# A vision tower on eight cores: the stage ahead of its main loop is rearranged

## The chip, the cores and the metric

The kernel runs on the 8 cores of one Trainium2 chip. Each core has TensorE (PE, with its weight loads as PEld), VectorE (DVE), ScalarE (ACT), GpSimd (POOL) and SyncE (SP), which run their own instruction streams and meet at semaphores. Transfers are issued here from SyncE's and ScalarE's queues. The metric is the device time of the slowest core, in microseconds; the time before is 232.87 us, the median of 3 runs (232.78 to 232.98).

## The reference, cut to what matters

Four images of 224 x 224 are cut into patches of 4 x 4, embedded into 128 numbers each, and sent through one gated delta attention layer and one feed-forward layer that is mixed from eight task vectors. What matters here is the start:

```python
emb = einsum('blk,ek->ble', patches, W) + b              # 3136 patches of 48 pixels, and a class token
h   = concat([cls, emb])                                 # 3137 tokens of 128
x   = layernorm(h)                                       # (h - mean) / sqrt(var + eps)
q_c, k_c, v_c = (dwconv_causal(x @ W_.T + b_, taps_) for each)   # 4 taps along the tokens
q, k, v = l2norm(silu(q_c)), l2norm(silu(k_c)), silu(v_c)
alpha, beta, gate = sigmoid(x @ Wa.T + ba), sigmoid(x @ Wb.T + bb), silu(x @ Wg.T + bg)
for each token t: state = alpha_t * (state - beta_t * (state @ k_t) k_t^T) + beta_t * v_t k_t^T;  o_t = state @ q_t
h = h + (norm(o) * gate) @ Wo.T + bo
h = h + feed_forward(layernorm(h))
```

## The kernel before

Two cores share an image: both run the whole attention over its 25 chunks of 128 tokens, and each does the feed-forward layer for its half. The attention loop takes two chunks to a step (G = 2), 13 steps (STEPS), and runs each step through seven stages. In turn t of the loop the stages work on steps e = t, f = t - 1, i = t - 2, and so on down to m = t - 6. The order of the work on each engine is written out by hand in a function body(e, f, i, jj, c, h, m), and every hand-over has a semaphore of its own.

The layer norm and the projections are folded. A chunk's pixels, two rows of ones and a constant row lie in xt, in partitions 64 to 114; partitions 0 to 63 of xt are zero, so that a product over 115 rows can be used. TensorE multiplies xt by We (L1419) into embed_bank; VectorE takes the statistics (L902, L910), GpSimd makes the reciprocal deviation rstd1 (L693, L698), TensorE transposes rstd1 so that it lies along the columns (L1338), and VectorE multiplies the pixels by it into xs (L967). ScalarE copies xs a second time, one column shifted, into partitions 0 to 50 (L474). Keys, values, queries and gates are then products of xs with the folded weights SA and SB (gates L1370, keys and values L1256 and L1257, queries L1304 and L1305).

The folded weights are made once, ahead of the loop or in its first turn (e == 0):
- SyncE issues, in this order: We (once We is cleared), the four tap tables cwA and cwB and the row cbs (once cbs is cleared), the output bias bo_rows, the weights nat, nw_col, gfc_bc, the later parts of xt, and all that the feed-forward layer needs. ScalarE issues the first part of xt, the projections rhs_all, their biases and the second part of xt.
- VectorE clears some twenty tiles (L753 to L770), then waits on the semaphore `zeroed`, writes rows of ones, and subtracts the mean from We into Wc (center_weights, L779 to L783). After the statistics of step 0 it copies the transposed Wc (fold_weights, L787), adds bo_rows to the embedding (L924), and multiplies the folded projections by the taps (fold_taps, L794 to L801), all of it ahead of L967. Behind L967 come output_weights and sub_masks (L805 to L819).
- TensorE runs eight products to warm up (L1146), then L1419, the transpose of Wc (L1152), and the folded projections: keys and values, then queries, into bank 5, gates and the two scalars into bank 6 (L1156 to L1163).
- ScalarE copies the gate part into SA (folded_parts, L428) ahead of L474.
- GpSimd makes masks, waits on `zeroed`, clears the zero rows of xt for steps 1 to 12 in three pieces (L644), and goes on to the loop.

Behind L1370 the first turn goes on: GpSimd's power L676, VectorE's L1039 and L1046 make the decay factors ab, TensorE transposes them (L1392), and VectorE scans them (L1070).

Of the kernel before, what the change touches and what calls it, by code (L numbers as in the profile page):

```python
# [62 lines left out]
X_PARTS = (0, 1, 2, 6, STEPS)  # L63
STAGES = 7
# [4 lines left out]
WARM_UP = 8  # L69
# [23 lines left out]
def vit_tower(nc, x, pick, embed, projections, biases, taps_kvq, norm_w, WoT, bo, gfc1_wT, gfc1_b, gfc2_wT, gfc2_b,  # L93
              W1, b1, W2, b2, ln_g, ln_b, tv_W1, tv_b1, tv_W2, tv_b2, tv_ln_g, tv_ln_b, out):
    ctx = ExitStack()
    with ctx:
# [204 lines left out]
        def at(b, w=C):  # L301
# [3 lines left out]
            folded pro_dve We_zero x_zero masks32_zero masks32_set ones_set xs_ones  # L305
# [12 lines left out]
         folded, pro_dve, We_zero, x_zero, masks32_zero, masks32_set, ones_set, xs_ones, h0_ps, h0_kept, stats1_done, mv1_ready, var1e_ready, rstd1_ready,  # L318
# [16 lines left out]
        def x_columns(i):  # L335
            return slice(X_PARTS[i] * G * C, min(X_PARTS[i + 1] * G, CHUNKS) * C)

# [72 lines left out]
        def _(act):  # L410
# [42 lines left out]
            def body(e, f, i, jj, c, h, m):  # L453
# [151 lines left out]
        def _(pool):  # L605
# [11 lines left out]
            pool.wait_ge(zeroed, 1)  # L617
# [23 lines left out]
            def body(e, f, i, jj, c, h, m):  # L641
                if e == 0:
                    for part in range(1, len(X_PARTS) - 1):
                        nc.gpsimd.memset(xt[0:HALF_ROWS, x_columns(part)], 0.0).then_inc(x_zero, 1)  # L644
# [63 lines left out]
                if e == 0:  # L708
                    level_masks()
                if on(jj):  # L710
# [41 lines left out]
        def _(dve):  # L752
            nc.vector.memset(We[:, :], 0.0).then_inc(We_zero, 1)  # L753
            nc.vector.memset(xt[0:HALF_ROWS, x_columns(0)], 0.0).then_inc(x_zero, 1)
            nc.vector.memset(cbs[:, :], 0.0).then_inc(We_zero, 1)
            nc.vector.memset(g_T[:, :], 1.0).then_inc(g_T_set, 1)
            nc.vector.memset(merge_w[:, 0, :], LN_MERGE)
            nc.vector.memset(merge_w[0:1, 1, :], 1.0 - NE * LN_MERGE).then_inc(merge_set, 1)
            for t in (Wc, WcT, state, logit, kn2, top_ones):
                nc.vector.memset(t[:, :], 0.0)  # L760
            nc.vector.memset(N6[:, :, :], 0.0)
            nc.vector.memset(SA[64:128, 256:386], 0.0)
            for t in xs:
                nc.vector.memset(t[:, :], 0.0)
            for t in X:
                nc.vector.memset(t[:, :, :], 0.0)
            nc.vector.memset(ssk[:, :], 1.0)
            nc.vector.memset(ssq[:, :], 1.0)
            nc.vector.memset(so2[:, :], 1.0)
            nc.vector.memset(Y[:, :, :], 0.0).then_inc(zeroed, 1)  # L770
            dve.wait_ge(zeroed, 1)
# [3 lines left out]
            ins.then_inc(xs_ones, 1)  # L775

# [13 lines left out]
            def fold_taps():  # L790
                dve.wait_ge(fold_ps, 1)
                dve.wait_ge(taps_in, 16 * len(conv_taps))
                kv, q = bank[5][:, 0:256], bank[5][:, 256:384]
# [3 lines left out]
                nc.vector.tensor_tensor(SA[:, 0:256], cbs[:, 0:256], SA[:, 0:256], ALU.add).then_inc(folded, 1)  # L797
                nc.vector.tensor_tensor(SA[:, 386:514], cwA[:, 256:384], q, ALU.mult).then_inc(pro_dve, 1)
# [4 lines left out]
            def output_weights():  # L803
# [3 lines left out]
                for t in Xd:  # L807
                    nc.vector.tensor_copy(t[:, :, :], ident32[:, :].unsqueeze(1).broadcast_to([D, G, SUB]))
                dve.wait_ge(w_in, W_IN)
# [84 lines left out]
            def body(e, f, i, jj, c, h, m):  # L894
# [246 lines left out]
        def _(pe):  # L1141
# [7 lines left out]
            def transpose_weights():  # L1149
# [3 lines left out]

            def fold_weights():
                pe.wait_ge(proj_in, 16 * len(projection))
                mm(bank[5][:, 0:256], onehot2[:, :], bias_row[:, 0:256], start=True, stop=False)  # L1156
                pe.wait_ge(WcT_ready, 1)
                mm(bank[5][:, 0:256], WcT[:, :], rhs_all[:, 0:256], start=False, stop=True)
                mm(bank[5][:, 256:384], onehot2[:, :], bias_row[:, 384:512], start=True, stop=False)
                mm(bank[5][:, 256:384], WcT[:, :], rhs_all[:, 384:512], start=False, stop=True).then_inc(fold_ps, 1)  # L1160
                for to, of, n in ((0, 256, 128), (128, 512, 2)):
                    mm(bank[6][:, to:to + n], WcT[:, :], rhs_all[:, of:of + n], start=True, stop=False)
                    ins = mm(bank[6][:, to:to + n], onehot2[:, :], bias_row[:, of:of + n], start=False, stop=True)  # L1163
                ins.then_inc(gate_ps, 1)
# [134 lines left out]
            def body(e, f, i, jj, c, h, m):  # L1299
# [34 lines left out]
                if on(f):  # L1334
# [4 lines left out]
                    ins.then_inc(r_ps, 1)  # L1339
                if on(m) and m < STEPS - 1:  # L1340
# [91 lines left out]
                if e == 0:  # L1432
                    transpose_weights()
# [130 lines left out]
```

## Time and profile before

| | |
|---|---|
| median of 3 runs | 232.87 us |
| profiled execution | 233.06 us |
| its span, slowest core (core 2) | 231.4 us |
| spans of the eight cores | 228.5 to 231.4 us |
| PE busy | 211.8 us, 92% |
| DVE busy | 187.8 us, 81% |
| ACT busy | 138.7 us, 60% |
| POOL busy | 103.8 us, 45% |

The span is from the first to the last instruction on one core; the profiled execution's time has what lies around it as well. Busy shares are averages over the stage ahead of the loop, the loop and the feed-forward layer. A timeline names an engine, a source line, the tiles written and read, and in brackets the time in which the engine had been idle and what ended that. The chain of waits is followed back from the last instruction. In the windows, PEclk is the granted TensorE clock as a share of the full one.

### The profile page before, as it was taken

The numbers are of one execution on the slowest core, as the hardware profiler recorded it, in microseconds if no ns is written. First come the engines' busy times: TensorE is split into PE (matmuls) and PEld (weight loads), VectorE is DVE, ScalarE is ACT, GpSimd is POOL, SyncE is SP. The second block draws the span as 40 slices with busy tenths as digits, with TensorE's granted clock in tenths as the row PEclk, the third lists the DMA queues.
The fourth block names the chain that finished last, engine by engine and source line by source line (L and its number), as shares of the span: only waits on it lengthen the run. The fifth ranks groups of instructions, "written<-read, shape, count | busy, mean of one in ns | idle before, by whom it ended". The sixth has DMA issues, their size and how long they took to land.

```text
span 231.4 us, 9457 instructions; the slowest of 8 cores (228.5 to 231.4 us)
## 1 busy us (share of the span) xinstructions
PE 211.8 (92%) x3325; PEld 180.8 (78%) x3325; DVE 187.8 (81%) x834; ACT 138.7 (60%) x568; POOL 103.8 (45%) x256
## 2 busy tenths in 40 slices
PE   8749999999999999999999999999988899999940
PEld 7536877989998999898989898977766688566940
DVE  7374778787989898989898998999988438976995
ACT  2014765858687868787777778877667244475010
POOL 4803344353645455554637263636445313302453
PEclk9758999999999999999999999999999887989996
DMA  4145895000000000000000000000000000000111
GB/s 115 46 123 125 238 274 181 4 3 3 4 4 3 0 7 1 8 0 6 0 8 3 0 4 4 4 4 3 3 4 1 0 0 3 0 0 1 48 45 57
DMA packets 9948, 7.75 MB, mean 33 GB/s; under 512 B 1419, under 2 KB 8511, under 8 KB 9902
## 3 DMA queue, kind: packets, MB, share of 16 engines
q1 hardware_dynamic: 9648, 6.78, 10.9%
q8 instruction: 27, 0.44, 0.8%
q10 hardware_dynamic: 254, 0.37, 0.5%
q14 instruction: 19, 0.16, 0.2%
HBM read 6.30 MB, written 0.85 MB: 31 GB/s over the span
## 4 chain that ended last, share of the span: by engine, by line
PE 71%; POOL 9%; issue 7%; DVE 5%; DMA 4%; SPq 1%; ACT 1%; POOLq 0%; DVEq 0%; ACTq 0%
PE bank L1256 5%; PE bank L1257 5%; PE bank L1475 5%; PE bank L1209 4%; DMA bo_rows<-in_L_attn_bo_dram 4%; PE bank L1186 4%; PE bank L1487 3%; PE bank L1370 3%; POOL oscale L639 2%; PE bank L1345 2%; PE bank L1346 2%; PE bank L1461 2%; PE bank L1304 2%; PE bank L1305 2%; PE bank L1296 2%
## 5 line engine op out<-in xcount | busy, mean ns | idle before, releaser
L639 POOL TENSOR_TENSOR oscale<-ovar,half_neg 128x2 f32<-128x2 f32 (+1 forms) x13 | 11.8, 904 | 34.4 <-DVE ovar L854 34.4
L1209 PE MATMUL bank<-Xd,newblk 32*32 32x32 f32 x800 | 16.5, 195 | 0.8 <-DVE newblk L837 0.6
L1186 PE MATMUL bank<-Yd,Bm 32*32 32x32 f32 x800 | 16.3, 194 | 0.0
L1256 PE MATMUL bank<-SA,xs 128*128 128x256 f32 x50 | 15.6, 396 | 0.0
L676 POOL TENSOR_TENSOR expo<-euler,logit 128x4 f32<-128x4 f32 x13 | 13.2, 1019 | 4.8 <-ACT logit L491 4.6
L1257 PE MATMUL bank<-SB,xs 128*128 128x256 f32 x50 | 15.3, 389 | 0.0
L1209 PEld LDWEIGHTS bank<-Xd,newblk 32*32 32x32 f32 x800 | 11.1, 106 | 5.4 <-DVE newblk L837 1.5
L1186 PEld LDWEIGHTS bank<-Yd,Bm 32*32 32x32 f32 x800 | 11.1, 105 | 4.3 <-DVE Yd L848 0.9
L848 DVE STREAM_TRANSPOSE Yd<-Xd 128x64 f32<-128x64 f32 (+1 forms) x52 | 12.6, 243 | 1.8
L706 POOL COPY Y<-Yd 32x64 f32<-32x64 f32 (+1 forms) x26 | 5.9, 228 | 17.0 <-DVE Yd L848 16.4
L715 POOL COPY X<-Xd 32x64 f32<-32x64 f32 (+1 forms) x52 | 11.9, 228 | 2.4
L883 DVE SCALAR_TENSOR_TENSOR state<-state,gsl,bank 128x128 f32<-128x128 f32 x25 | 8.5, 339 | 5.3 <-PE bank L1242 5.2
L837 DVE TENSOR_TENSOR newblk<-bank,masks 128x64 f32<-128x64 f32 (+1 forms) x52 | 10.9, 210 | 1.5 <-PE bank L1186 1.0
L1475 PE MATMUL bank<-kept,w1T 128*128 128x512 f32 (+1 forms) x32 | 11.9, 522 | 0.0
L474 ACT COPY xs<-xs 51x259 f32<-51x259 f32 (+1 forms) x13 | 5.2, 398 | 11.1 <-DVE xs L967 11.0
L846 DVE TENSOR_TENSOR Xd<-bank,Xd 128x64 f32<-128x64 f32 (+1 forms) x52 | 11.0, 212 | 0.4 <-PE bank L1209 0.2
L451 ACT COPY ogT<-bank 128x256 f32<-128x256 f32 (+1 forms) x13 | 4.7, 364 | 10.9 <-PE bank L1290 10.9
L1257 PEld LDWEIGHTS bank<-SB,xs 128*128 128x128 f32 x50 | 9.8, 197 | 1.5
L562 ACT ACTIVATE relu_h<-bank,gfc_bc 128x128 f32<-128x128 f32 (+1 forms) x25 | 8.9, 361 | 3.4 <-PE bank L1442 3.4
L518 ACT ACTIVATE vt<-kvg,vshift,knorm 128x128 f32<-128x128 f32 x25 | 10.8, 478 | 0.0
L1222 PE MATMUL bank<-state,kT 128*128 128x128 f32 x50 | 10.3, 289 | 0.1
L1070 DVE TENSOR_TENSOR_SCAN decay<-bank,ident 128x128 f32<-128x128 f32 x25 | 9.1, 405 | 1.5 <-PE bank L1392 1.2
(230 smaller groups left out, 757.4 us busy)
## 6 DMA issues: line engine op xcount, KB each, us to landing
tv<-in_L_ffn_tv_W_dram SPq DMA_DIRECT2D x16, 256.0 KB
out_dram<-y SPq DMA_DIRECT2D x3, 256.0 KB, 2.3
xt<-in_x_dram SPq DMA_DIRECT2D x1, 331.5 KB
rhs_all<-in_projections_dram ACTq DMA_DIRECT2D x1, 257.0 KB
w1nat<-in_L_ffn_W_dram SPq DMA_DIRECT2D x1, 256.0 KB
w2nat<-in_L_ffn_W_dram SPq DMA_DIRECT2D x1, 256.0 KB
xt<-in_x_dram SPq DMA_DIRECT2D x1, 204.0 KB
cwA<-in_taps_dram SPq DMA_DIRECT2D x2, 96.0 KB
```

The costliest lines, as they stand in the source:

```text
L518: ins = nc.scalar.activation(vt[jj % 2][:, b, :], kvg[jj % 5][:, b, D:2 * D], ACT.Identity, bias=vshift[:, b:b + 1], scale=knorm[jj % 3][: ...
L639: nc.gpsimd.tensor_tensor(oscale[:, 0:n], ovar[:, 0:n], half_neg[:, 0:n], ALU.pow).then_inc(oscale_ready, 1)
L676: nc.gpsimd.tensor_tensor(expo[:, :], euler[:, :], logit[:, :], ALU.pow).then_inc(expo_ready, 1)
L715: ins = nc.gpsimd.tensor_copy(X[jj % 2][sub(r), 0:n, sub(r)], Xd[jj % 3][sub(r), 0:n, :])
L837: nc.vector.tensor_tensor(newblk[k][:, 0:n, :], split(blk, n, SUB), masks32[:, MASKED.index(k), :].unsqueeze(1).broadcast_to([D, n, SUB]), ...
L846: nc.vector.tensor_tensor(Xd[s % 3][:, 0:n, :], split(level_ps(k)[1], n, SUB), Xd[s % 3][:, 0:n, :], ALU.add).then_inc(X_of, 1)
L848: nc.vector.transpose(flat(Yd[s % 3][:, 0:n, :]), flat(Xd[s % 3][:, 0:n, :])).then_inc(Y_of, 1)
L1186: ins = mm(blk[sub(r), b], Bm[s % 3][sub(r), b, sub(r)], Yd[s % 3][sub(r), b, :], start=True, stop=True)
L1209: ins = mm(xps[sub(r), b], newblk[k][sub(r), b, :], Xd[s % 3][sub(r), b, :], start=True, stop=True)
L1256: mm(t, xs[f % 2][:, now:now + C], SA[:, 0:256], start=True, stop=False)
L1257: return mm(t, xs[f % 2][:, before:before + C], SB[:, 0:256], start=False, stop=True)
L1475: mm(bank[(0, 1, 4, 5)[k]][:, 0:w], w1T[:, k, :], flat(hnT_kept[:, slots[0]:slots[-1] + 1, :]), start=True, stop=True).then_inc(hid_ps, 1)
```

## The change

- bo_rows is issued right behind We, ahead of the taps.
- The zero rows of xt are cleared in six pieces (CLEARED): the first by VectorE, the second by GpSimd behind its masks in turn 0, the others at the head of GpSimd's turns 1 to 4. L1419 waits for the piece of its step.
- Clearing of X, N6, state, g_T, merge_w and Y moves from the front of VectorE into clear_tiles, behind xs of step 0. A semaphore xs_zero takes the place of `zeroed` ahead of the rows of ones; GpSimd waits on `zeroed` in turn 1 and not at the start.
- TensorE warms up with 6 products. It folds keys and values in one pair of products, with the bias first; gates, queries and the two scalars follow as one pair of 258 columns into bank 6, behind the transpose of rstd1 of step 0.
- ScalarE copies the gate part in two pieces, behind L474 of step 0.
- VectorE multiplies the query part by its taps behind xs of step 0, once ScalarE's copy is done; the weights for the output product and gfc1 move to turn 1.

```diff
@@ constants
+CLEARED = (0, 1, 2, 4, 7, 10, STEPS)
-WARM_UP = 8
+WARM_UP = 6
@@ helpers
+        def cleared_part(s):
+            return max(i for i in range(len(CLEARED) - 1) if CLEARED[i] <= s)
+        def clear_x(engine, i):
+            engine.memset(xt[0:HALF_ROWS, CLEARED[i] * G * C:min(CLEARED[i + 1] * G, CHUNKS) * C], 0.0).then_inc(x_zero, 1)
@@ SyncE
                 sp.dma_start(dst, src).then_inc(we_in, 16)
+            sp.dma_start(bo_rows[:, :], bo.partition_broadcast(D)).then_inc(bo_in, 16)
             sp.wait_ge(We_zero, 2)
             for dst, src in conv_taps:
                 sp.dma_start(dst, src).then_inc(taps_in, 16)
-            sp.dma_start(bo_rows[:, :], bo.partition_broadcast(D)).then_inc(bo_in, 16)
@@ ScalarE
-                nc.scalar.copy(SA[0:64, 256:386], bank[6][0:64, 0:130]).then_inc(gate_kept, 1)
+                nc.scalar.copy(SA[0:64, 256:384], bank[6][0:64, 0:D])
+                nc.scalar.copy(SA[0:64, 384:386], bank[6][0:64, 2 * D:2 * D + 2]).then_inc(gate_kept, 1)
...
-                    if e == 0:
-                        folded_parts()
                     nc.scalar.copy(xs[e % 2][0:KX, 1:w + 1], xs[e % 2][UP, 0:w]).then_inc(xs_shifted, 1)
+                    if e == 0:
+                        folded_parts()
@@ GpSimd
-            pool.wait_ge(zeroed, 1)
...
-                if e == 0:
-                    for part in range(1, len(X_PARTS) - 1):
-                        nc.gpsimd.memset(xt[0:HALF_ROWS, x_columns(part)], 0.0).then_inc(x_zero, 1)
+                if 1 <= e < len(CLEARED) - 2:
+                    clear_x(nc.gpsimd, e + 1)
+                if e == 1:
+                    pool.wait_ge(zeroed, 1)
...
                     level_masks()
+                    clear_x(nc.gpsimd, 1)
@@ VectorE
-            nc.vector.memset(xt[0:HALF_ROWS, x_columns(0)], 0.0).then_inc(x_zero, 1)
+            clear_x(nc.vector, 0)
             nc.vector.memset(cbs[:, :], 0.0).then_inc(We_zero, 1)
...
-            nc.vector.memset(Y[:, :, :], 0.0).then_inc(zeroed, 1)
-            dve.wait_ge(zeroed, 1)
+            dve.wait_ge(xs_zero, 1)
...
+            def clear_tiles():
+                for t in X:
+                    nc.vector.memset(t[:, :, :], 0.0)
+                nc.vector.memset(N6[:, :, :], 0.0)
+                nc.vector.memset(state[:, :], 0.0)
+                nc.vector.memset(g_T[:, :], 1.0).then_inc(g_T_set, 1)
+                nc.vector.memset(merge_w[:, 0, :], LN_MERGE)
+                nc.vector.memset(merge_w[0:1, 1, :], 1.0 - NE * LN_MERGE).then_inc(merge_set, 1)
+                nc.vector.memset(Y[:, :, :], 0.0).then_inc(zeroed, 1)
...
                 nc.vector.tensor_tensor(SA[:, 0:256], cbs[:, 0:256], SA[:, 0:256], ALU.add).then_inc(folded, 1)
+            def fold_query_taps():
+                dve.wait_ge(gate_kept, 1)
+                q = bank[6][:, D:2 * D]
                 nc.vector.tensor_tensor(SA[:, 386:514], cwA[:, 256:384], q, ALU.mult).then_inc(pro_dve, 1)
...
                 if e == 0:
-                    output_weights()
+                    fold_query_taps()
+                    clear_tiles()
+                    first_inverse()
                     sub_masks()
+                if e == 1:
+                    later_weights()
@@ TensorE
+            def fold_bias(t, of, n):
+                mm(t[:, 0:n], onehot2[:, :], bias_row[:, of:of + n], start=True, stop=False)
+            def fold_product(t, of, n):
+                return mm(t[:, 0:n], WcT[:, :], rhs_all[:, of:of + n], start=False, stop=True)
...
+                fold_bias(bank[5], 0, 2 * D)
                 pe.wait_ge(WcT_ready, 1)
+                fold_product(bank[5], 0, 2 * D).then_inc(fold_ps, 1)
+            def fold_gates_and_queries():
+                fold_bias(bank[6], 2 * D, 2 * D + 2)
+                fold_product(bank[6], 2 * D, 2 * D + 2).then_inc(gate_ps, 1)
...
                     ins.then_inc(r_ps, 1)
+                    if f == 0:
+                        fold_gates_and_queries()
...
-                    pe.wait_ge(x_zero, x_part(e) + 1)
+                    pe.wait_ge(x_zero, cleared_part(e) + 1)
```

first_inverse and later_weights are the two halves of output_weights: identities for the small inverses, and the weights Wo_T and gfc1_T.

## Rows read from the trace of the kernel before

**Rows 1.** Spans of the cores: us from first to last instruction, mean granted clock

```profile
core 2: 231.4 us, clock 0.951
core 3: 228.5 us, clock 0.965
```

**Rows 2.** Chain of waits, core 2, before the loop: start us, us, what

```profile
4.71 8.21 DMA bo_rows<-in_L_attn_bo_dram
```

**Rows 3.** The tile bo_rows on core 3: its transfer from issue to landing

```profile
DMA to landing us min/median/max: 3.1/3.1/3.1
```

**Rows 4.** Timeline of VectorE, core 2: start us, us, instruction, [idle before <- what ended it]

```profile
3.53 0.55 DVE L766 MEMSET X<- 128x256 f32 x2
...
5.57 1.50 DVE L783 TENSOR_SCALAR Wc<-We,wmean 51x128 f32<-51x128 f32 x1
...
12.95 0.42 DVE L924 TENSOR_TENSOR kept<-bank,bo_rows 128x256 f32<-128x256 f32 x1 [4.92 <-DMA bo_rows<-in_L_attn_bo_dram]
13.29 0.41 DVE L794 TENSOR_TENSOR SA<-cwA,bank 128x256 f32<-128x256 f32 x1
...
14.29 0.28 DVE L798 TENSOR_TENSOR SA<-cwA,bank 128x128 f32<-128x128 f32 x1
...
14.99 0.43 DVE L967 TENSOR_TENSOR xs<-bank,xt 50x256 f32<-50x256 f32 x1
...
16.17 0.28 DVE L810 TENSOR_SCALAR Wo_T<-nat,nw_col 128x128 f32<-128x128 f32 x1
...
16.76 0.76 DVE L819 TENSOR_REDUCE masks<-masks 128x16 f32<-128x64 f32 x4
...
18.82 0.18 DVE L1046 RECIPROCAL ab<-expo 128x4 f32<-128x4 f32 x1
```

**Rows 5.** Timeline of TensorE's products, core 2, same columns

```profile
1.05 3.79 PE L1146 MATMUL bank<-ones 128*128 128x128 f32 x16 [1.05 <-POOL ones L606]
4.63 1.06 PE L1419 MATMUL bank<-We,xt 115*128 115x128 f32 x4
...
8.08 0.70 PE L1158 MATMUL bank<-rhs_all,WcT 128*128 128x256 f32 x2
...
15.97 1.24 PE L1370 MATMUL bank<-SA,xs 128*128 128x130 f32 x4 [1.80 <-ACT xs L474]
...
19.83 0.38 PE L1392 MATMUL bank<-ident,ab 128*128 128x128 f32 x2
```

**Rows 6.** Timelines of ScalarE and GpSimd, core 2, same columns

```profile
12.23 0.26 ACT L428 COPY SA<-bank 64x130 f32<-64x130 f32 x1 [8.33 <-PE bank L1163]
15.52 0.41 ACT L474 COPY xs<-xs 51x259 f32<-51x259 f32 x1 [3.03 <-DVE xs L967]
...
4.37 2.62 POOL L644 MEMSET xt<- 64x256 f32 x3 [2.39 <-DVE Y L770]
```

**Rows 7.** Timeline of SyncE's queue, core 2: the issues of the transfers

```profile
1.09 0.42 SPq L387 DMA_DIRECT2D We<-in_embed_dram  x1
1.76 1.16 SPq L390 DMA_DIRECT2D cwA<-in_taps_dram  x2
```

**Rows 8.** Transfers by tile, whole span: queue, count, KB each

```profile
rhs_all<-in_projections_dram ACTq DMA_DIRECT2D x1, 257.0 KB
...
cwA<-in_taps_dram SPq DMA_DIRECT2D x2, 96.0 KB
...
xt<-in_x_dram ACTq DMA_DIRECT2D x2, 51.0 KB
```

**Rows 9.** Windows, core 2: us, engines' busy us (instructions), PEclk, DMA share, GB/s

```profile
2.00:6.00 4.00, 3.69 (x18) 3.39 (x16) 3.57 (x23) 1.49 (x2) 1.63 (x3) 1.00 0.71 173
6.00:7.00 1.00, 0.00 (x0) 0.00 (x0) 1.00 (x1) 0.00 (x0) 1.00 (x2) 1.00 0.51 124
7.00:8.00 1.00, 0.78 (x3) 0.43 (x3) 0.93 (x6) 0.00 (x0) 0.14 (x2) 1.00 0.03 5
8.00:10.00 2.00, 2.00 (x8) 1.38 (x8) 0.03 (x1) 0.00 (x0) 1.92 (x6) 0.74 0.05 15
```

More of the change, by code:

```diff
@@ L304, in vit_tower @@
         names = """we_in taps_in proj_in bo_in w_in pick_in zeroed con Wc_ready WcT_ps WcT_ready fold_ps gate_ps gate_kept
-            folded pro_dve We_zero x_zero masks32_zero masks32_set ones_set xs_ones
+            folded pro_dve We_zero x_zero xs_zero masks32_zero masks32_set ones_set xs_ones
             h0_ps h0_kept stats1_done mv1_ready var1e_ready rstd1_ready r_ps hist_ready xs_ready xs_shifted
@@ L317, in vit_tower @@
         (we_in, taps_in, proj_in, bo_in, w_in, pick_in, zeroed, con, Wc_ready, WcT_ps, WcT_ready, fold_ps, gate_ps, gate_kept,
-         folded, pro_dve, We_zero, x_zero, masks32_zero, masks32_set, ones_set, xs_ones, h0_ps, h0_kept, stats1_done, mv1_ready, var1e_ready, rstd1_ready,
+         folded, pro_dve, We_zero, x_zero, xs_zero, masks32_zero, masks32_set, ones_set, xs_ones, h0_ps, h0_kept, stats1_done, mv1_ready, var1e_ready, rstd1_ready,
          r_ps, hist_ready, xs_ready, xs_shifted, gates_ps, gates_ready, kv_ps, k_ready, v_ready, logit_ready, expo_ready, expo1_ready, ab_ready,
@@ L753, in _ @@
             nc.vector.memset(We[:, :], 0.0).then_inc(We_zero, 1)
-            nc.vector.memset(xt[0:HALF_ROWS, x_columns(0)], 0.0).then_inc(x_zero, 1)
+            clear_x(nc.vector, 0)
             nc.vector.memset(cbs[:, :], 0.0).then_inc(We_zero, 1)
[L756 to L759, printed above, removed]
+            for t in (Wc, WcT, top_ones, logit, kn2):
                 nc.vector.memset(t[:, :], 0.0)
-            nc.vector.memset(N6[:, :, :], 0.0)
+            for t in (ssk, ssq, so2):
+                nc.vector.memset(t[:, :], 1.0)
             nc.vector.memset(SA[64:128, 256:386], 0.0)
             for t in xs:
[L764 to L769, printed above, removed]
-            nc.vector.memset(Y[:, :, :], 0.0).then_inc(zeroed, 1)
-            dve.wait_ge(zeroed, 1)
+                ins = nc.vector.memset(t[:, :], 0.0)
+            ins.then_inc(xs_zero, 1)
+            dve.wait_ge(xs_zero, 1)
             nc.vector.memset(top_ones[0:1, :], 1.0)
@@ L792, in fold_taps @@
                 dve.wait_ge(taps_in, 16 * len(conv_taps))
-                kv, q = bank[5][:, 0:256], bank[5][:, 256:384]
+                kv = bank[5][:, 0:256]
                 nc.vector.tensor_tensor(SA[:, 0:256], cwA[:, 0:256], kv, ALU.mult).then_inc(pro_dve, 1)
@@ L801, in fold_taps, with first_inverse @@
                 nc.vector.tensor_tensor(SA[:, 386:514], cbs[:, 256:384], SA[:, 386:514], ALU.add).then_inc(folded, 1)
-            def output_weights():
+            def first_inverse():
                 dve.wait_ge(con, 2)
@@ L808, in output_weights, with later_weights @@
                     nc.vector.tensor_copy(t[:, :, :], ident32[:, :].unsqueeze(1).broadcast_to([D, G, SUB]))
+            def later_weights():
                 dve.wait_ge(w_in, W_IN)
@@ L1147, in _, with fold_weights @@
             pe.wait_ge(we_in, 16 * len(embedding))
-            def transpose_weights():
+            def fold_bias(t, of, n):
+                mm(t[:, 0:n], onehot2[:, :], bias_row[:, of:of + n], start=True, stop=False)
+            def fold_product(t, of, n):
+                return mm(t[:, 0:n], WcT[:, :], rhs_all[:, of:of + n], start=False, stop=True)
+            def fold_weights():
                 pe.wait_ge(con, 2)
@@ L1152, in transpose_weights @@
                 tr(bank[3][:, 0:D], Wc[:, :], ident[:, :]).then_inc(WcT_ps, 1)
-            def fold_weights():
                 pe.wait_ge(proj_in, 16 * len(projection))
-                mm(bank[5][:, 0:256], onehot2[:, :], bias_row[:, 0:256], start=True, stop=False)
+                fold_bias(bank[5], 0, 2 * D)
                 pe.wait_ge(WcT_ready, 1)
[L1158 to L1164, printed above, removed]
+                fold_product(bank[5], 0, 2 * D).then_inc(fold_ps, 1)
+            def fold_gates_and_queries():
+                fold_bias(bank[6], 2 * D, 2 * D + 2)
+                fold_product(bank[6], 2 * D, 2 * D + 2).then_inc(gate_ps, 1)
             def level_blocks(k, s):
@@ L1432, in body @@
                 if e == 0:
-                    transpose_weights()
                     fold_weights()
```

## Prediction

> **What bounds the kernel now.** I read four views in this order: the spans of all cores, the chain of waits of the slowest core, the engines' timelines over its first 20 us, and the busy windows with their DMA rate.
>
> The reported time is that of the slowest core. Core 2 takes 231.4 us and core 3 228.5 us [rows 1]. The difference is made before the loop: on core 2 the chain runs for 8.21 us through one transfer, the bias rows bo_rows, issued at 4.71 [rows 2]; VectorE idles 4.92 us for them before L924 [rows 4]; on core 3 the same transfer lands 3.1 us after its issue [rows 3]. Behind L924 the chain on core 2 is short: three wide and three narrow tap products from 13.29 (the wide ones until 14.29), L967 at 14.99 for 0.43 us, ScalarE's copy L474 at 15.52 for 0.41 us, the first gate product L1370 at 15.97 [rows 4 to 6]. From there on the loop is filled by TensorE, and nothing in the change makes a step of that loop shorter. So the change is worth what it brings L1370 forward on the slowest core, less what it puts behind L1370.
>
> The profiled execution took 233.06 us, its span 231.4 us, so 1.66 us lie around the span. The median of the runs is 232.87 us, 0.19 below; I make the sum on 233.06 and take 0.19 off at the end.
>
> **The change, part by part.**
>
> *Earlier centring.* The memsets of X, Y, N6, state and merge_w leave the front of VectorE: 512 + 128 + 132 + 128 + 256 = 1156 columns. L766 clears 512 in 0.55 us [rows 4], so this is 1156 / 512 x 0.55 = 1.24 us. Centring, which ends at 5.57 + 1.50 = 7.07, would so end at 5.83. Its last step, L783, then falls too: it takes 1.50 us where L810, the same operation on more rows, takes 0.28, and it overlaps the clearing of xt by GpSimd, L644, from 4.37 to 6.99 [rows 4, 6]. The change takes L644 away from there, another 1.22 us: centred weights at about 4.6, bounded above by 5.8 if L783 is long for another reason. Two warm-up products fewer (8 make 16 passes in 3.79 us [rows 5]) free TensorE 0.95 us earlier, so L1419, at 4.63 for 1.06 us, may begin at 3.7 if its inputs are in; from both sides it is worth 0 to 0.95.
>
> The Trainium skill, SBUF — State Buffer, section Who interferes with whom, says that VectorE and GpSimd share a port pair as an exclusive lock, held for a whole instruction, and that a tensor_scalar can need it. The trace agrees: 1.50 us beside 0.28.
>
> *Folding in two products.* The transpose and the key and value part end at 8.08 + 0.70 = 8.78 [rows 5], 1.7 us behind the centred weights; from 4.6 to 4.8 (L1419 ahead of it) that is 6.5. The gate part, which ScalarE's L428 waits for until 12.23 [rows 6], moves behind the transpose of rstd1 and no longer stands ahead of L794. It costs two products of 258 columns, 1.4 us by L1158's 0.70 for 256, in TensorE's idle time before L1370. By compute alone the first tap product could start at 6.5 instead of 13.29. The result is off the path only if the four tap tables are there.
>
> *Bias rows first.* This decides the size. bo_rows would be issued at about 1.5, right behind the embedding (1.09 + 0.42), and the taps, now from 1.76 on, some 0.2 us later [rows 7]. The queue's contents up to the last tap grow by 64 KB. Ahead of bo_rows now go 257 + 2 x 51 + 4 x 96 = 743 KB [rows 8], 0.76 MB; core 2 moves 4 x 173 + 124 = 816 kB from 2 to 7 us [rows 9], so the taps land now at about 6.6 us. Together with the bias rows it is 0.83 MB, just more than that; and from 7 to 8 only 5 GB/s move, from 8 to 10 15 GB/s, 35 kB in 3 us [rows 9]. If the memory is as slow at that time as now, the end of the taps takes the place of the end of the bias rows, and lands inside this slow stretch. No row shows when a tap lands with the bias rows ahead of it. The bounds are 7.0 us (all of it lands before the slow stretch) and 12.9 us (the landing of the bias rows now, 4.71 + 8.21). I take 9.5: the slow stretch is hit by the last 10 to 20 kB only, and 35 kB pass by 10.
>
> From the landing T of the taps to L1370: wide products 1.00 us (13.29 to 14.29), handover 0.04, L967 0.43, handover 0.09, L474 0.41, then the gate weights, which ScalarE now copies behind L474 rather than ahead of it, 0.26 for L428 and some 0.2 for the second small copy, 0.04 to TensorE: 2.5 us [rows 4 to 6]. L1370 at 9.5 + 2.5 = 12.0 instead of 15.97, 4.0 us earlier. At the lower bound T = 7.0 it would be 6.5, at the upper 0.6.
>
> *What stands behind L1370 now.* VectorE waits for the gate weights before the three narrow products (14.29 to 14.99, 0.70), then clears the tiles (1.24), then builds identities and masks: L967's end at 15.42 to L819's end at 17.52 is 2.10, less 0.39 for L810 and its neighbour, which move on by a step. That is 3.65 us after L1370's start; with the two small operations that make the alphas (0.37 together, the second is L1046 at 18.82) ab is there at +4.0 to +4.2. Now L1392, which needs it, runs at 19.83, +3.86 [rows 4, 5]. So 0.2 to 0.5 comes back; I take 0.45, since L1392 leads to the scan and the statistics of step 1 on VectorE, which have little room. L1370 to L1392 runs on a granted clock of 0.5 (the level of 1.2 GHz begins in the window from 8 to 10, mean 0.74 [rows 9]); at the level of 2.4 GHz it would be half as long, but ab is later than either. The two weights of 0.39 us that move into step 1 stand ahead of its transpose: 0 to 0.4, I take 0.2.
>
> *Clearing in pieces.* GpSimd now clears 256, 512, 768, 768 and 640 columns; by L644 (2944 columns in 2.62 us [rows 6]) 0.23, 0.46, 0.68, 0.68 and 0.57 us. The first two stand in the prologue, the rest ahead of steps 2 to 4, where GpSimd has nothing queued but the history copy of the step, which waits for ScalarE. I cost them at nothing; without that cover, 1.9 us in all. GpSimd also waits for the cleared tiles in step 1, with the history copy and the power for the gates queued behind it; the tiles are clear about 2 us after L1370's start, and the gates' logits come no sooner than 1.3 us after it, so this costs at most 0.7 us to an operation that VectorE, busy to +3.65, can't use yet: nothing.
>
> Sum: 4.0 - 0.45 - 0.2 = 3.35. 233.06 - 3.35 = 229.7, less 0.19: **229.5 us**.
>
> **The rivals.**
> 1. *The taps all land before the slow stretch.* For it: core 3 lands the bias rows in 3.1 us [rows 3], and a queue that has 0.25 us to spare before the first tap takes part of them there. Against it: all eight cores must do so, as the slowest counts. T from 7.0 to 8.0: 227.0 to 228.0.
> 2. *The slow reads move to the taps.* For it: the 35 kB in 3 us, and that it is the last packet that counts, not the mean rate. T from 10.5 to 12.5 gives 230.5 to 232.5.
> 3. *Slower: the bias rows stay slow and hold up the taps behind them.* If core 2 needs 8.21 us for the rows from 1.5, they land at 9.7; the taps, which take about 4.9 us from 1.76 to 6.6 now, would then land up to 14.6 if all of that comes afterwards. L1370 is then at 17.1, 1.1 later than now, and with 0.65 behind it 234.6 us. It decides from T = 12.8 (no change), 13.3 for slower. Against it: part of the slow landing is waiting behind the taps, which goes.
> 4. *The clears in the loop hold VectorE up*, as L644 held L783: each of the three by its length at most, so 229.5 + 0.6 to 1.9 = 230.1 to 231.4. Against it: few VectorE operations of steps 2 to 4 are copies or tensor_scalars of any size.
>
> Beside rival 3, the Trainium skill, DMA: Bandwidth & Descriptors, section Queues, rings and completion order, says that on each DMA engine descriptors are consumed in ring order. By it, bias rows that are read slowly hold the taps of their ring. That the trace can't show by itself, as no landing of a tap stands in it.
>
> **How the numbers follow.** Forecast (T from 8 to 10.5, 228.0 to 230.5, likeliest 229.5): 0.45. Rival 1: 0.18. Rival 2: 0.15. Rival 3: 0.13, of it 0.08 slower and 0.05 no change. Rival 4: 0.09, its time inside the range. A measurement of this kernel can tell about 0.2%, 0.47 us, from no change. Faster 0.85, same 0.07, slower 0.08. The range leaves out half of rival 1 and rival 3: 227.3 to 232.4.
>
> **What would show it.** Right: L783 at about 0.3 us; the transpose of the centred weights before 5.5; L924 without its 4.92 us wait; L794 waiting for a transfer rather than for TensorE on the slowest core; L1370 there at 12; L1046 some 4 us behind L1370. Wrong: L794 at 6.5 to 7.5 on every core (then the time is near 227), or at 12 and later on one (then nothing is left); a VectorE operation that lasts as long as a clear in steps 2 to 4; L1392 to the end of the span longer by over 1 us than now.

## The result, and the profile after

The changed kernel takes 230.87 us (median of 20 runs) where the kernel before takes 233.26 us in the same comparison: ratio 0.9886, 95% interval 0.9866 to 0.9905. A second comparison on another chip, further down, gives 0.9848 (0.9803 to 0.9893). The forecast, 229.5 of 232.87 us, is a ratio of 0.9855. The profiled execution took 229.82 us where the sum, made against the profiled execution before, said 229.7. The chip shows two states, and ratios compare executions in the faster one; the traces of the two runs with the tail's fillers alone are of the slower one, in which one core loses its clock at 36 to 39 us, and there the other seven cores are read.

The spans of the cores after, against [rows 1]:

```profile
core 0: 228.1 us, clock 0.961
core 2: 226.6 us, clock 0.956
core 4: 224.9 us, clock 0.979
```

The slowest core is now core 0. Its chain of waits ahead of the loop, against [rows 2]:

```profile
4.46 5.37 DMA cbs<-in_biases_dram
12.33 1.21 PE bank L1397 x4
```

The transfer that ends last has changed from bo_rows to cbs, the last one of the taps. The next rows are core 0's timelines, of VectorE, TensorE and GpSimd, against [rows 4 to 6]. The line numbers have moved: L783 is L797, L924 is L944, L794 is L808, L967 is L987, L1046 is L1070, L1152 is L1182, L1158 is L1177, L1338 is L1363, L1370 is L1397, L1392 is L1419. In the experiments they shift by a few lines more; the tiles tell which row is which.

```profile
4.33 0.29 DVE L797 TENSOR_SCALAR Wc<-We,wmean 51x128 f32<-51x128 f32 x1
...
7.61 0.42 DVE L944 TENSOR_TENSOR kept<-bank,bo_rows 128x256 f32<-128x256 f32 x1 [1.75 <-DMA bo_rows<-in_L_attn_bo_dram]
9.93 0.42 DVE L808 TENSOR_TENSOR SA<-cwA,bank 128x256 f32<-128x256 f32 x1 [1.90 <-DMA cbs<-in_biases_dram]
...
11.05 0.43 DVE L987 TENSOR_TENSOR xs<-bank,xt 50x256 f32<-50x256 f32 x1
...
15.92 0.18 DVE L1070 RECIPROCAL ab<-expo 128x4 f32<-128x4 f32 x1
...
4.76 0.45 PE L1182 MATMUL bank<-ident,Wc 128*128 128x128 f32 x1
...
5.92 0.70 PE L1177 MATMUL bank<-rhs_all,WcT 128*128 128x256 f32 x2
...
12.33 1.21 PE L1397 MATMUL bank<-SA,xs 128*128 128x130 f32 x4 [1.78 <-ACT SA L438]
...
16.25 0.38 PE L1419 MATMUL bank<-ident,ab 128*128 128x128 f32 x2
...
14.23 0.19 POOL L665 COPY xs<-xs 128x3 f32<-128x3 f32 x1 [4.22 <-DVE Y L789]
```

The reader is to see three things. The centring takes 0.29 us, and key and value weights are folded at 6.62 (5.92 + 0.70). From there VectorE of core 0 waits twice, for the bias rows and then for the taps; three of the eight cores show the first wait and every one the second, with L808 between 8.27 and 9.93. The first gate product stands at 12.33 where the slowest core had 15.97 before; over the eight cores L1370 starts at 13.4 to 16.0 (mean 14.4), L1397 at 10.7 to 12.3 (mean 11.3).

Windows of core 0 after, against [rows 9]:

```profile
2.00:6.00 4.00, 4.00 (x18) 3.31 (x16) 3.08 (x21) 1.49 (x2) 0.29 (x2) 1.00 0.87 114
6.00:7.00 1.00, 0.61 (x2) 0.21 (x2) 0.00 (x0) 0.00 (x0) 0.92 (x2) 1.00 0.85 99
7.00:8.00 1.00, 0.00 (x0) 0.00 (x0) 0.40 (x1) 0.00 (x0) 1.00 (x4) 1.00 0.76 219
8.00:10.00 2.00, 1.82 (x6) 0.99 (x6) 0.10 (x2) 0.00 (x0) 1.93 (x6) 0.72 0.62 121
```

And of core 2 after, on which the taps had landed by 8.27:

```profile
8.00:10.00 2.00, 0.49 (x2) 0.08 (x1) 1.52 (x4) 0.09 (x1) 1.99 (x6) 0.68 0.14 18
```

On core 0 the stretch from 7 to 10 us is no longer slow (219 and 121 GB/s instead of 5 and 15), and fewer bytes move before 6 us, 114 GB/s instead of 173. On core 2, whose taps are in, the rate is low again.

### The profile page after: what moved, and what is told of

It is laid out like the page before. It is cut to its first block, busy times and chain, and to the rows that moved or that the text cites. A ratio compares the mean times of both kernels' runs of the same rounds, so it can differ in the third digit from the quotient of the medians.

```text
span 228.1 us, 9435 instructions; the slowest of 8 cores (224.9 to 228.1 us)
## 1 busy us (share of the span) xinstructions
PE 209.1 (92%) x3313; PEld 177.8 (78%) x3313; DVE 186.2 (82%) x834; ACT 138.7 (61%) x569; POOL 103.6 (45%) x258
## 4 chain that ended last, share of the span: by engine, by line
PE 61%; DVE 13%; POOL 11%; issue 8%; DMA 2%; ACT 2%; SPq 1%; POOLq 0%; DVEq 0%; ACTq 0%
PE bank L1281 5%; PE bank L1282 5%; PE bank L1234 4%; PE bank L1211 4%; DVE w2T L1119 3%; PE bank L1397 3%; DVE w1T L1119 3%; POOL oscale L648 2%; PE bank L1372 2%; DMA cbs<-in_biases_dram 2%; PE bank L1373 2%; PE bank L1290 2%; PE bank L1329 2%; PE bank L1330 2%; PE bank L1321 2%
## 5 line engine op out<-in xcount | busy, mean ns | idle before, releaser
L1211 PEld LDWEIGHTS bank<-Yd,Bm 32*32 32x32 f32 x800 | 11.4, 105 | 4.3 <-DVE Yd L868 0.9
L528 ACT ACTIVATE vt<-kvg,vshift,knorm 128x128 f32<-128x128 f32 x25 | 10.8, 478 | 0.0
L1267 PEld LDWEIGHTS bank<-Zn,kd 128*128 128x128 f32 x50 | 8.8, 190 | 1.7 <-ACT Zn L449 0.6
```

What stands on the lines that cost most here:

```text
L1211: ins = mm(blk[sub(r), b], Bm[s % 3][sub(r), b, sub(r)], Yd[s % 3][sub(r), b, :], start=True, stop=True)
```

## The experiments

Each ratio is against the kernel before on the same chip: 233.48 us for the first four, 235.01 us for the next four, 233.12 us for the last four. Where an expectation is in microseconds it has some 233 us before in mind, so for the second four the ratio is to be set against it. "The rest" is a core's span less the start of its first gate product.

**The bias rows behind the taps again.** Is their place worth anything?

```diff
-            sp.dma_start(bo_rows[:, :], bo.partition_broadcast(D)).then_inc(bo_in, 16)
...
                 sp.dma_start(dst, src).then_inc(taps_in, 16)
+            sp.dma_start(bo_rows[:, :], bo.partition_broadcast(D)).then_inc(bo_in, 16)
```

> The changed kernel with one line moved back: the bias rows are issued behind the taps again. Theory (the last of the transfers that VectorE needs ahead of L987 sets the start of L1397 on the slowest core): the bias rows land at 8 to 13 us again, L944 waits for them and L808 runs right behind, L1397 at up to 15.4 on the slowest core, so some 232.5 us (231.5 to 233.3). Rival (the gain is that of the rearranged computation, the order of the transfers is worth nothing): as the changed kernel, 230.7 us.

232.26 us, ratio 0.9938 (0.9908 to 0.9967): about half of the gain is gone. VectorE and TensorE of core 4:

```profile
11.92 0.42 DVE L944 TENSOR_TENSOR kept<-bank,bo_rows 128x256 f32<-128x256 f32 x1 [6.00 <-DMA bo_rows<-in_L_attn_bo_dram]
...
12.49 0.66 PE L1363 MATMUL bank<-ident,rstd 128*128 128x128 f32 x2 [5.82 <-DVE kept L944]
...
15.96 1.21 PE L1397 MATMUL bank<-SA,xs 128*128 128x130 f32 x4 [0.50 <-ACT SA L438]
```

The wait for the bias rows is back and is now worse placed: TensorE's transpose of rstd1 waits for kept, and the folding of the gates queues behind that transpose. On six cores L1397 starts at 12.1 to 13.0, on two at 14.6 and 16.0; these two have the longest spans, 230.6 and 229.6 us. On the others the later gates cost little: on five of the six the rest is 213.5 to 214.0 us, against 214.1 to 216.4 in the changed kernel, and their spans are 225.7 to 227.0. These five keep the full granted clock from 16 until 189 us or longer; of the changed kernel's cores one does so for about as long, until 188. More on this at the tail's fillers.

**The kernel before, with the bias rows first and nothing else.**

```diff
                 sp.dma_start(dst, src).then_inc(we_in, 16)
+            sp.dma_start(bo_rows[:, :], bo.partition_broadcast(D)).then_inc(bo_in, 16)
...
-            sp.dma_start(bo_rows[:, :], bo.partition_broadcast(D)).then_inc(bo_in, 16)
```

> The kernel before with that one line moved and nothing else. Theory: the 4.9 us wait of L924 goes, but L794 then waits for the folded products (9.7 to 11.0 us on the cores whose bias rows were early) and L1338 stands behind all of them, so L1370 is at 13.4 to 14.8 on every core: 231.5 to 232.2 us, 1 to 1.5 below before. Rival (order is worth nothing): 233.2 us. Rival (order is all of it): 230.7 us.

233.26 us, ratio 1.0009 (0.9982 to 1.0037): nothing, against what I had expected. Core 2, VectorE and then TensorE:

```profile
7.94 0.42 DVE L924 TENSOR_TENSOR kept<-bank,bo_rows 128x256 f32<-128x256 f32 x1
11.45 0.42 DVE L794 TENSOR_TENSOR SA<-cwA,bank 128x256 f32<-128x256 f32 x1 [3.09 <-PE bank L1160]
...
8.74 1.22 PE L1158 MATMUL bank<-rhs_all,WcT 128*128 128x256 f32 x2
```

kept is there at 7.94 without a wait, and then the old order of folding, all of it ahead of L794, ends last: L1158 takes 1.22 us on this core and 0.70 in [rows 5], and on core 5, where it takes 0.70 too, the granted clock from 9 to 12 us is 0.51, so that the folding behind it is slow there as well. The first gate product starts at 13.4 to 15.2 us, against 13.4 to 16.0 before. So the prologue had two bounds, the bias rows and the folding; the first experiment takes away only the second, this one only the first. And the bound that I had read, the bias rows, is not there in each execution: in the second trace of the prologue before (the kernel before with the tail's fillers, further down) they land 2.9 to 4.3 us after their issue on all eight cores, seven cores wait for the folding at L794, and the slowest first gate product starts at 14.95.

**No transfer of the four tap tables.** GpSimd sets them to a constant, so the convolution's weights are not the reference's; the row cbs still comes by a transfer.

```diff
-            for dst, src in conv_taps:
+            for dst, src in conv_taps[4:]:
...
+            nc.gpsimd.memset(cwA[:, :], 0.1)
+            nc.gpsimd.memset(cwB[:, :], 0.1).then_inc(taps_set, 1)
```

> The changed kernel without the four tap transfers: the tap tables are set to a constant by GpSimd instead, so the convolution's weights are not the reference's. It gives the floor that the computation sets. Theory: L808 starts at 6.5 to 7 us, behind the folded product, L1397 at about 9 on every core, so 227 us (226.5 to 227.8) and little scatter between cores. Rival (computation or its clock bounds the stage at 10 to 11 us anyway): 229 us or more.

229.06 us, ratio 0.9809 (0.9767 to 0.9852): I had expected 227. Core 0, VectorE and TensorE:

```profile
7.05 0.42 DVE L812 TENSOR_TENSOR SA<-cwA,bank 128x256 f32<-128x256 f32 x1 [0.91 <-PE bank L1181]
...
5.69 0.69 PE L1178 MATMUL bank<-few_rows 1*128 1x256 f32 x2 [0.49 <-DMA few_rows<-in_biases_dram]
...
9.52 1.20 PE L1401 MATMUL bank<-SA,xs 128*128 128x130 f32 x4 [1.02 <-ACT SA L439]
```

And TensorE of core 7, the last one:

```profile
6.76 1.22 PE L1181 MATMUL bank<-rhs_all,WcT 128*128 128x256 f32 x2
...
9.49 1.23 PE L1181 MATMUL bank<-rhs_all,WcT 128*128 128x258 f32 x2
11.21 1.20 PE L1401 MATMUL bank<-SA,xs 128*128 128x130 f32 x4 [0.50 <-ACT SA L439]
```

The wide products now wait for TensorE, as the compute bound of 6.5 in the prediction said (7.05 here, with 0.49 us for the biases' transfer in it), and gates start at 9.1 to 11.2 us. The landing of the taps is therefore what bounds the wide tap products of the changed prologue, but what is left in it is small: 0.4 to 0.8% (0.9809, from four runs, beside 0.9848 and 0.9886; the interval reaches 0.9852). The rival of this run, with its 229 us, is right in part: on cores 2 and 7 the folded products take 1.22 us where core 0 needs 0.70, and there the gate fold ends last and the gates start at 10.7 and 11.2. On core 1 of the changed kernel, the second last with 11.94, it is the same.

**Nobody waits for the bias rows.** They go behind the taps; step 0 keeps the embedding by a copy, and the bias is added after the masks.

```diff
                     if e == 0:
-                        dve.wait_ge(bo_in, 16)
+                        nc.vector.tensor_copy(of_step(h1_kept, e), split(embed_bank, n, D)).then_inc(h0_kept, 1)
...
                     sub_masks()
+                    dve.wait_ge(bo_in, 16)
+                    nc.vector.tensor_tensor(of_step(h1_kept, 0), of_step(h1_kept, 0), bo_rows[...], ALU.add)
```

> The changed kernel with the bias rows issued behind the taps and nothing ahead of the loop waiting for them: step 0 keeps the embedding by a plain copy, and the bias rows are added behind the masks. Theory (64 KB ahead of the taps delay them): taps land at 7 to 8.3 us, L1397 at 9.7 to 10.8, so 228 to 229.2 us. Rival (the reads are slow from 7 us on, whatever is queued, and hit the taps either way): 230.3 to 231 us, as the changed kernel.

229.56 us, ratio 0.9822 (0.9788 to 0.9857). VectorE of core 0, on which the taps land last:

```profile
5.75 0.41 DVE L944 COPY kept<-bank 128x256 f32<-128x256 f32 x1
8.96 0.42 DVE L809 TENSOR_TENSOR SA<-cwA,bank 128x256 f32<-128x256 f32 x1 [2.80 <-DMA cbs<-in_biases_dram]
```

L809 stands at 7.5 to 9.0 us instead of 8.3 to 9.9 (7.8 to 9.5 in the second execution of the changed kernel), the first gate product at 10.7 to 11.4 instead of 10.7 to 12.3 (10.2 to 11.9). So the bias rows did hold up the taps a little in the changed kernel (the third rival's mechanism, at 0.5 to 1.0 us on the core where the taps come last). The DMA packets in the traces say the same: those of 1536 bytes, the size of a row of the tap tables, end at 8.1 us in the mean of the cores in the changed kernel and at 7.4 here, and at 7.5 to 8.1 in all five traced executions with the bias rows first against 6.9 to 7.8 in the eight with them behind (means 7.9 and 7.3). The upper ends that I had expected (8.3 for the taps, 10.8 for the gates, 229.2 for the time) are passed by 0.4 to 0.7 us, and whether the run is faster than the changed kernel is open: its interval lies below that of the first comparison and overlaps that of the second. The Trainium skill, DMA: Bandwidth & Descriptors, section Queues, rings and completion order, says that on each DMA engine descriptors are consumed in ring order; the direction here agrees with it.

**All clears of xt by GpSimd at once, beside the centring.**

```diff
-                if 1 <= e < len(CLEARED) - 2:
-                    clear_x(nc.gpsimd, e + 1)
...
                         nc.gpsimd.memset(xs[0][:, 0:HIST], 0.0).then_inc(hist_ready, 1)
+                        for part in range(1, len(CLEARED) - 1):
+                            clear_x(nc.gpsimd, part)
```

> The changed kernel with the zero rows of xt cleared in one go by GpSimd, behind the history rows of step 0, so that the clears lie beside the centring as before. Theory: the last step of the centring, L783 before, waits for the end of the clears as it did (2 us instead of 0.29), the folded key and value product ends near 9 us instead of 6.6, and since the taps land at 8.2 to 9.8 most of that is hidden: 0 to 0.7 us over the changed kernel's 230.7. Rival (the rearranged computation carries the gain by itself): all 2 us of it show, 232.5 us or more. Rival (the pieces in the loop cost time): faster than the changed kernel by 0.5 us or more.

231.90 us, ratio 0.9877 (0.9837 to 0.9918), the changed kernel's. Core 3, VectorE and GpSimd:

```profile
4.34 0.46 DVE L796 TENSOR_SCALAR Wc<-We,wmean 51x128 f32<-51x128 f32 x1
...
3.95 2.77 POOL L345 MEMSET xt<- 64x256 f32 x5
```

I had expected the centring to wait for the end of the clears, some 2 us. It takes 0.42 to 0.48 us on the eight cores, between 0.29 and 1.50. The clears last 2.77 us in all, as L644 does (2.62), but in five pieces: the one that L796 meets has 512 columns and ends at 4.72, 0.08 us ahead of L796's end. In the kernel before, the last of L644's three pieces has 1664 columns (7 steps of 256, less the chunk that is missing), 1.5 us of its 2.62, and L783 ends 0.08 us after L644. So the centring is held for the piece that is running, not for the sum of them: the size of the pieces is what costs. The Trainium skill, SBUF — State Buffer, section Who interferes with whom, has the lock held for a whole instruction; both rows agree with it. In time, nothing shows, since the taps come some three to five microseconds later.

**The clears and identities of the loop's tiles ahead of the folding,** on top of the late bias rows:

```diff
                     if e == 0:
+                        clear_tiles()
+                        first_inverse()
                         fold_taps()
...
                     fold_query_taps()
-                    clear_tiles()
-                    first_inverse()
                     sub_masks()
```

> d_bo_late with the tiles cleared and the identities made ahead of the tap products, in the time in which VectorE waits for the taps, instead of behind L987. Theory: what stands behind the first gate product costs only where TensorE is done with the keys and values before the decay factors are there; ab comes at about +2.5 us instead of +3.9, and the transpose of the alphas moves from +4.2 to +2.5 on a core at the full clock and hardly at all on one at the lower level: 228.6 to 229.3 us, at best 0.7 below d_bo_late. Rival (the work behind the gates costs its whole length): 228 us.

231.59 us, ratio 0.9855 (0.9808 to 0.9901); its interval and that of the version without it overlap. ab is there 2.7 us after the first gate product instead of 3.9, yet nothing of it shows in the time: TensorE is busy with keys and values until then, at a pace that the next run shows.

**Filler products around the folding,** one behind the key and value fold and five behind the gate fold, on top of that:

```diff
                 fold_product(bank[6], 2 * D, 2 * D + 2).then_inc(gate_ps, 1)
+                for _ in range(5):
+                    mm(bank[7][:, 0:D], ones[:, :], ones[:, :], start=True, stop=True)
```

> f_early with one product of ones behind the folded keys and values and five behind the folded gates, which TensorE runs while it waits for the taps. Theory (on most cores the granted clock falls at 8 to 9 us and stays low until 14 to 16, over the first gates, keys and values): if the fillers hold it, L1397 to L1419 goes from 4.2 to about 2.7 us, 1 to 1.5 us off: 227.5 to 228.3 us. Rival (the clock falls all the same, or other waits bound these steps): as f_early, 228.6 to 229.3 us.

230.37 us, ratio 0.9790 (0.9749 to 0.9831). TensorE of core 3 without the fillers, then of core 5 with them:

```profile
11.16 1.20 PE L1406 MATMUL bank<-SA,xs 128*128 128x130 f32 x4 [0.92 <-ACT SA L440]
12.16 1.06 PE L1290 MATMUL bank<-SA,xs 128*128 128x256 f32 x2
...
15.57 0.63 PE L1428 MATMUL bank<-ident,ab 128*128 128x128 f32 x2
```
```profile
10.54 2.34 PE L1202 MATMUL bank<-ones 128*128 128x128 f32 x10
12.67 1.01 PE L1410 MATMUL bank<-SA,xs 128*128 128x130 f32 x4
13.52 0.60 PE L1294 MATMUL bank<-SA,xs 128*128 128x256 f32 x2
...
15.46 0.43 PE L1432 MATMUL bank<-ident,ab 128*128 128x128 f32 x2
```

The fillers take 2.34 us and put the gates 1.5 us later than on the core without, and the products behind them take 0.60 us instead of 1.06: the transposed alphas come at the same time (15.46 and 15.57). The median is 1.2 us under that of the run before, but the intervals overlap, so a gain isn't shown.

**Filler products in the tail,** on top of the late bias rows: two ahead of the transposed output and of the output product of step STEPS - 2, more behind the loop and two behind the b2 product.

```diff
-BUSY = (3, 2, 3, 2)
+BUSY = (3, 2, 4, 4)
...
+                    if m == STEPS - 2:
+                        keep_busy(2)
                     transposed_output(m)
```

> d_bo_late with more filler products in the stage between the loop and the feed-forward layer (2 ahead of each of two small steps, 4 instead of 3, 4 instead of 2, and 2 ahead of the mixed weights). Theory (the time from the first gate product to the end is 213.5 to 214.2 us where the clock holds from 178 to 190, 215.2 to 216.5 us where it falls there, so on the slowest core it is nearly always the latter): 227.5 to 228.3 us. Rival (the fillers stand in the way or the clock falls all the same): 229.3 us or more.

228.97 us, ratio 0.9760 (0.9712 to 0.9808). As it also holds the late bias rows, the next runs take the two apart. Six of its eight cores keep the clock from 178 to 190 us, two lose it at 179 and 180.

**The changed kernel once more, on the chip of the last three runs.**

> The changed kernel once more, on the same chip as the others. Theory (the time follows the core on which the four tap tables land last, which differs from execution to execution, and a late fall of the clock on that core): the wide tap products of the slowest core at 8.5 to 11 us, behind a transfer on every core, first gate products at 10.5 to 13 us, rest 215 to 216.5 on most cores, ratio 0.986 to 0.991. Rival (the profiled execution of 229.8 us was typical and the others disturbed): wide tap products at 9.9 or earlier on all cores and a median under 230 us where before has 233.3.

229.80 us, ratio 0.9848 (0.9803 to 0.9893). L808 stands at 7.8 to 9.5 us, behind a transfer on every core, and L1397 at 10.2 to 11.9. The ratio lies just below the range of the theory, and the two signs of the rival are there: no wide product later than 9.9, and a median under 230. So the profiled execution of the first comparison was no exception; why the median there is a microsecond higher stays open, and the two intervals overlap.

**The changed kernel with the tail's fillers alone.** The diff is that of the run before last.

> The changed kernel with only the filler products of the tail added. Theory (the granted clock falls to half at 178 to 190 us on most cores, and this costs about 2 us behind the first gate product): fewer cores show the fall, the rest from the first gate product to the end is 214 to 215.5 on most cores instead of 215.55 on average, ratio 0.980 to 0.984. Rival (the fillers do nothing, the gain of the earlier run with them was that of the late bias rows): ratio 0.986 to 0.990 as the changed kernel.

228.79 us, ratio 0.9801 (0.9761 to 0.9842). Windows of the changed kernel again, core 5, and of this one, core 6; their first gate products start at 11.89 and 11.64, their spans are 228.1 and 226.0:

```profile
180.00:184.00 4.00, 4.00 (x17) 3.44 (x17) 1.93 (x8) 0.27 (x1) 1.62 (x4) 0.50 0.00 0
184.00:188.00 4.00, 4.00 (x24) 3.72 (x24) 0.35 (x1) 1.44 (x6) 0.72 (x2) 0.71 0.00 0
```
```profile
180.00:184.00 4.00, 3.59 (x24) 2.85 (x24) 1.90 (x9) 0.64 (x2) 2.15 (x5) 1.00 0.00 0
184.00:188.00 4.00, 4.00 (x34) 3.76 (x33) 1.22 (x5) 2.12 (x10) 0.20 (x1) 1.00 0.02 4
```

Part of the larger count is the fillers themselves. What both cores run there shows the pace: the 128x256 pair of L1303 takes 1.22 us on the first core and 0.70 on the second, the pair of L1468 (L1472 with fillers) 1.06 and 0.70. The rest is 216.2 us on the first core and 214.4 on the second. On seven of the eight cores with fillers the clock holds there and the rest is 213.8 to 214.8; on the eighth it falls at 36 us already, and the rest is 220.7. In the changed kernel again it is 215.7 to 216.8 on seven cores, and 214.6 on the one that keeps its clock until 188 us. In the times alone the gain is not shown, as the two intervals overlap.

**The kernel before with the tail's fillers alone.**

> The kernel before with only the filler products of the tail added. Theory: the late fall of the clock is no part of the change, so the kernel before gains as much from them as the changed one, ratio 0.991 to 0.996. Rival (they are worth something only where the first gate product comes early): 0.998 to 1.002.

232.12 us, ratio 0.9947 (0.9908 to 0.9985). The rest is 213.3 to 214.3 us on seven cores, 215.1 to 215.9 on the eight without fillers; on the remaining one, whose clock falls at 39 us, it is 218.5. The late fall of the clock is thus no part of the change: it costs the kernel before about as much.

**Both kinds of filler, with the late bias rows.**

> The version with the bias rows behind the taps, the clears ahead of the folding, one and five filler products around the folding, and the filler products of the tail (four and four behind the loop, two ahead of each of the last two output steps, two behind the last b2 product). Theory (the two kinds of filler act on different stretches, 8 to 16 us and 175 to 195 us): the gains multiply, 0.979 x 0.976 / 0.983 = 0.972 of before; first gate product to the end 212 to 214 us on most cores. Rival (both are worth only what the prologue without the wait for the bias rows is worth, and the rest is scatter): 0.976 to 0.982, rest 214 to 216 us.

228.02 us, ratio 0.9778 (0.9739 to 0.9816): the lowest median of the four on that chip, some 1.8 us under the changed kernel. The rest is 212.1 to 213.9, as expected, though three of the eight cores lose the clock at 178.5 to 180.5 us; the ratio expected, 0.972, is missed. Its interval overlaps that of the tail's fillers alone, so the two are not ranked, and the factors don't simply multiply.

## Why the prediction was right, and where it wasn't

*Earlier centring: right.* 0.29 us against 0.3; the transpose of the centred weights at 4.76, before 5.5; folded at 6.62 against 6.5.

*Folding in two products and bias rows first: right in sum, wrong in how it is shared.* "Bias rows first. This decides the size" doesn't hold: alone this is worth nothing (1.0009), folding and centring alone 0.6%, and both 1.1 to 1.5%. I had read the bias rows on the slowest core of one execution as the bound and not looked at what is next; it was the folding, with which the slowest core's gates start at 15.23 instead of 15.97 in the run with the bias rows first, and at 14.95 in the second execution of the prologue before, where the bias rows are early on every core. That both were changed together is why the sum holds.

*T, the landing of the taps: right in size, by luck, as the reason was wrong.* Taken 9.5, measured 9.93 on the slowest core (9.48 in the second execution). The step "the slow stretch is hit by the last 10 to 20 kB only, and 35 kB pass by 10" fails: 35 kB in 3 us was not the pace of the memory at that time. On the core that counts, 219 and 121 GB/s move in the same stretch, where [rows 9] have 5 and 15; rates like those come back on core 2, whose taps are in. So the low rate did not go with the hour. What makes T late is shown in part: the bias rows ahead of the taps (some 0.6 us), and on core 0 the lower rate before 6 us. On core 3, the second to last, 81 GB/s from 7 to 8 us and 73 from 8 to 10 stand ahead of its 9.47. Why the rates differ from core to core stays open.

*From T to the gates: right.* 12.33 - 9.93 = 2.40 against 2.5; L1397 at 12.33 against 12.0.

*Behind the gates: mis-sized.* The forecast had 0.45 for ab and 0.2 for the moved weights. ab comes at +3.59 and its transpose at +3.92 instead of +3.86. On the slowest core the rest grows from 215.4 to 215.8 (231.4 - 15.97, 228.1 - 12.33), 0.4 of the 0.65; over the eight cores its mean is 215.6 before and after, so on average nothing was paid there (216.0 in the second execution, 0.4 more). The term for ab is the one that is too large: its transpose moves by 0.06 and not by 0.45, as TensorE is busy with keys and values until then. What else the 0.4 on the slowest core is made of is not shown. GpSimd's wait for the tiles (4.22 us) costs nothing, as forecast.

*The median.* The profiled execution agrees to 0.1 us, in part because two errors cancel: the gates come 0.3 us later than forecast, and the rest grows by 0.25 less. The median of 20 runs lies 1.4 us above the forecast, inside the range but above the likeliest stretch of 228.0 to 230.5; the kernel before took 0.4 us more in that comparison too. Of the forecast gain of 3.4 us, 2.4 came there, and 3.3 in the second comparison. Two things spread the time that the sum left out: which core the taps reach last, and the clock at 180 us. In the profiled execution core 0 loses by both against core 4: L1397 1.6 us later (10.74 on core 4), and 1.7 us more of rest. How the 20 runs share this out can't be read, as one of them was traced, and one of the six of the second comparison.

*The rivals.* The first, all taps by 8 us, didn't happen, and its price was too good: without any transfer of the taps the ratio is 0.9809, 228.4 of 232.87 us, where it said 227 to 228. The second, T from 10.5: on none of the sixteen cores of the two traced executions. The third, slower: its mechanism is there at 0.5 to 1.0 us on the core that is last, far from the price of slower. The fourth, clears that hold VectorE in the loop: three clears run at 19.1, 26.5 and 36.5 us for 0.62 to 0.73 us each, and no VectorE instruction near the first two is longer than its like elsewhere.

## What to carry to other kernels

When one late transfer ends the chain, find out what would end it if the transfer were free, core by core: here the folding stood right behind the bias rows (with the bias rows out of the way the slowest core's gates started at 15.23 instead of 15.97), and removing either alone gave half or nothing. Take a second trace before building on a slow transfer: the one of 8.21 us was there in one of the two executions traced of the old prologue. A slow window in a profile may belong to the transfer in it, not to the time; don't carry its rate over to what will stand there next. When the slowest of many cores counts, a saving at the start comes out smaller than on one core, for the core that is last there need not be the one that is last at the end.

## What the runs showed of the hardware that was not expected

- The granted clock falls to its half level, 1.2 GHz, late in the kernel on most cores, at 178 to 190 us, with no long wait ahead of it: on core 5 of the changed kernel's second execution TensorE is busy for 2.99 us of the four from 176 to 180 and never waits for more than 0.55 us. Core 3 of that execution, busy for 2.99 us too, keeps its clock until 188.7. This costs 1.7 to 1.9 us of the rest: its mean is 216.0 in the changed kernel and 215.6 in the kernel before, and with the tail's fillers 214.3 and 213.7, leaving out in each the one core whose clock falls at 36 to 39 us already. With these fillers alone the clock holds through that stretch on seven of eight cores of the changed kernel and on all eight of the kernel before; with the late bias rows as well it holds on six, and with both kinds of filler on five.
- A VectorE tensor_scalar beside GpSimd's clears was held for one piece of them: 0.42 to 0.48 us among pieces of 256 to 768 columns, 1.50 us beside a piece of 1664.
- The bias rows, 64 KB that each partition reads from the same 512 bytes, took 3.0 to 8.2 us to land in one execution, depending on the core, and 2.9 to 4.3 in another with the same order of transfers.
